# Routing layer norm of two attention stages: squares, sums and scaling by block on ScalarE

## The edit

The routing norm no longer makes a centred tile `r_xc`. ScalarE squares each of the eight blocks of an image from `state` with the negated mean as bias, and writes each block's sum to `r_sqsum`. VectorE keeps the sums, the mean and the variance, and multiplies `r_negmean` by `r_rstd` into a new `r_shift`. ScalarE then makes `r_xn` block by block from `state`, with `r_rstd` as scale and `r_shift` as bias. On ScalarE the squares stay in unit 4 of the step, and the scaling is in unit 2, behind `copy_xT`.

```diff
--- before.py
+++ after.py
@@ -1172,7 +1172,7 @@
         w = {"q": sb("w_q", [P, 2, P]), "out": sb("w_out", [P, CS]), "sum": sb("w_sum", [P, CS])}
         if own_kv:
             w["k"], w["bias"] = sb("w_k", [P, P]), sb("w_bias", [P, 2])
-        r_xc, r_sq = sb("r_xc", [P, NBLK, C]), sb("r_sq", [P, NBLK, C])
+        r_sq, r_shift = sb("r_sq", [P, NBLK, C]), sb("r_shift", [P, NBLK])
         r_sums, r_negmean, r_sqsum, r_var, r_rstd = (sb(f"r_{k}", [P, NBLK]) for k in ("sums", "negmean", "sqsum", "var", "rstd"))
         r_xn = [sb(f"r_xn{i}", [P, NBLK, C]) for i in range(AHEAD)]
         put_x = r_xn if capacity is None else [sb(f"put_x{i}", [P, NBLK, C + 2]) for i in range(AHEAD)]
@@ -1244,7 +1244,8 @@
             "logits_ps", "logits", "less_best", "expo", "hot", "counts_ps", "counts", "step", "r_idx", "tail"))
         s_put = [sem(f"put{i}") for i in range(AHEAD)]
         s_put_x = sem("put_x")
-        LN_STEPS, NORM_STEPS, SUM_STEPS = 4, 2, 4
+        LN_STEPS, R_STEPS, NORM_STEPS, SUM_STEPS = 4, 2, 2, 4
+        s_r_shift = sem("r_shift")
         PER = NBLK * picks * 16
         CHOICE = 7 * picks
         GATES = 2 + 2 * picks + (2 + picks if picks > 1 else 0)
@@ -1460,29 +1461,19 @@
                     x = tokens(r)
                     if part == 0:
                         wait_apart(dve, s_norm, NORM_STEPS * 2 * (r + 1), s_carrier)
+                        wait_above(dve, s_r_xn, r)
                         dve.tensor_reduce(r_sums[:], x, AX.X, ALU.add).then_inc(s_r_ln, 1)
-                        dve.wait_ge(s_r_ln, r * LN_STEPS + 1)
+                        dve.wait_ge(s_r_ln, r * R_STEPS + 1)
                         dve.tensor_scalar(r_negmean[:], r_sums[:], -1.0 / C, None, ALU.mult).then_inc(s_r_ln, 1)
-                        dve.wait_ge(s_r_ln, r * LN_STEPS + 2)
-                        wait_above(dve, s_r_xn, r)
-                        dve.tensor_tensor(r_xc[:], x, r_negmean[:].unsqueeze(2).to_broadcast([P, NBLK, C]), ALU.add).then_inc(s_r_ln, 1)
                     else:
                         dve.wait_ge(s_r_sq, r + 1)
-                        dve.tensor_reduce(r_sqsum[:], r_sq[:], AX.X, ALU.add).then_inc(s_r_ln, 1)
-                        dve.wait_ge(s_r_ln, r * LN_STEPS + 4)
                         dve.tensor_scalar(r_var[:], r_sqsum[:], 1.0 / C, EPS_LN, ALU.mult, ALU.add).then_inc(s_r_var, 1)
 
             def r_normalize(r, mod, round):
 
                 if there(r):
                     dve.wait_ge(s_r_rstd, r + 1)
-                    if capacity is None:
-                        wait_above(dve, s_put[mod], round * PER)
-                    else:
-                        wait_above(dve, s_put_x, r - 2)
-                    wait_above(dve, s_r_T_ps, r - 2)
-                    dve.tensor_tensor(r_xn[mod][:], r_xc[:], r_rstd[:].unsqueeze(2).to_broadcast([P, NBLK, C]),
-                                      ALU.mult).then_inc(s_r_xn, 1)
+                    dve.tensor_tensor(r_shift[:], r_negmean[:], r_rstd[:], ALU.mult).then_inc(s_r_shift, 1)
 
             def wide(t):
                 return t.unsqueeze(2).to_broadcast(FULL)
@@ -1766,8 +1757,24 @@
 
             def r_square(r):
                 if there(r):
-                    act.wait_ge(s_r_ln, r * LN_STEPS + 3)
-                    act.activation(r_sq[:], r_xc[:], ACT.Square).then_inc(s_r_sq, 1)
+                    act.wait_ge(s_r_ln, r * R_STEPS + 2)
+                    wait_above(act, s_r_var, r)
+                    for b in range(NBLK):
+                        last = act.activation(r_sq[:, b, :], state[:, r * NBLK + b, :], ACT.Square, bias=r_negmean[:, b:b + 1],
+                                              accum_out=r_sqsum[:, b:b + 1])
+                    last.then_inc(s_r_sq, 1)
+
+            def r_normalize(r, mod, round):
+
+                if there(r):
+                    act.wait_ge(s_r_shift, r + 1)
+                    if capacity is None:
+                        wait_above(act, s_put[mod], round * PER)
+                    wait_above(act, s_r_T_ps, r - 2)
+                    for b in range(NBLK):
+                        last = act.activation(r_xn[mod][:, b, :], state[:, r * NBLK + b, :], ACT.Identity, bias=r_shift[:, b:b + 1],
+                                              scale=r_rstd[:, b:b + 1])
+                    last.then_inc(s_r_xn, 1)
 
             def copy_put(m, mod, round):
 
@@ -1822,6 +1829,7 @@
                         exp_logits(n - 3)
                     if v == 2:
                         copy_xT(n + 2, two)
+                        r_normalize(n - 2, *back(mod, round, 2))
                         copy_put(n - 2, *back(mod, round, 2))
                     if v == 3:
                         copy_counts(n - 3)
@@ -1842,6 +1850,7 @@
             steps(act, prologue, step)
             copy_ctx(NIMG - 1, 1)
             for n in range(NIMG, NIMG + 3):
+                r_normalize(n - 2, (n - 2) % AHEAD, (n - 2) // AHEAD)
                 exp_logits(n - 3)
                 copy_counts(n - 3)
                 copy_put(n - 2, (n - 2) % AHEAD, (n - 2) // AHEAD)
```

## The computation

```python
def _ln_t(v, eps=1e-05):
    m = jnp.mean(v, axis=-1, keepdims=True)
    s = jnp.var(v, axis=-1, keepdims=True)
    return (v - m) / jnp.sqrt(s + eps)
...
t = t + _L2_attn_ref(_ln_t(t), ...)
t = t + _L2_ffn_ref(_ln_t(t), ...)      # top 2 of 8 gated experts
t = t + _L3_attn_ref(_ln_t(t), L3_attn_W)
t = t + _L3_ffn_ref(_ln_t(t), ...)      # top 1 of 8 experts, with a capacity
x = _from_tokens(t, x)
```

## Where the time went without the edit

| | before |
|---|---|
| time, median of 3 runs | 3754.37 us (3754.07 to 3757.52) |
| the profiled execution: its time, its span | 3751.88 us, 3750.1 us |
| busy: TensorE, VectorE, ScalarE, GpSimd | 3020.2, 2471.2, 1655.0, 1616.4 us |
| l2a: first to last exponential starts | 1324.7 to 1839.6 us |
| l3a: first to last exponential starts | 2833.5 to 3422.6 us |
| mean granted TensorE clock | 0.913 of full speed |

### Profiler output for the unedited kernel

How to read it: one execution, slowest core, us unless ns; L and a number is a source line. 1 busy time by engine, 2 the same in 40 slices (tenths; PEclk the granted TensorE clock), 3 DMA queues, 4 the chain that set the end, 5 groups by cost and what they waited for, 6 DMA issues and landing times. The chain is left out here.

```text
span 3750.1 us, 87843 instructions
## 1 busy us (share of the span) xinstructions
PE 3020.2 (81%) x30699; PEld 1377.3 (37%) x30699; DVE 2471.2 (66%) x4577; ACT 1655.0 (44%) x2579; POOL 1616.4 (43%) x1964
## 2 busy tenths in 40 slices
PE   5995888888888498888859999999927787786684
PEld 3452444444444233333422222222202333333453
DVE  3665777878877569999834444444426787786564
ACT  0221677767767354444314444444414343343332
POOL 0001566656656204566751111111156567755574
PEclk9997999999999699999859999999958888897897
DMA  1112100000000000000121111111120000000114
GB/s 41 46 42 84 69 14 15 9 15 14 14 9 9 17 1 11 15 15 18 30 62 34 38 34 38 35 36 38 34 36 17 15 20 20 20 11 9 35 41 108
DMA packets 217131, 109.61 MB, mean 29 GB/s; under 512 B 189496, under 2 KB 192861, under 8 KB 216774
## 3 DMA queue, kind: packets, MB, share of 16 engines
q1 hardware_dynamic: 188246, 70.82, 7.8%
q0 software_dynamic: 28528, 34.01, 3.1%
HBM read 56.76 MB, written 51.02 MB: 29 GB/s over the span
## 5 line engine op out<-in xcount | busy, mean ns | idle before, releaser
L2266 DVE TENSOR_TENSOR l2e_h<-l2e_act,l2e_ps 114x512 f32<-114x512 f32 x432 | 296.9, 687 | 475.9 <-ACT l2e_act L2240 475.9
L1034 PE MATMUL dcn_ps_t<-dcn_win,dcn_hat_x 64*32 64x160 f32 x18496 | 494.1, 326 | 33.7 <-DVE dcn_prod L942 25.9
L2291 PE MATMUL l2e_ps<-l2e_xT,l2e_wi 64*114 64x512 f32 x1728 | 466.2, 631 | 0.7 <-ACT l2e_xT L2228 0.7
L2240 ACT ACTIVATE l2e_act<-l2e_ps 114x512 f32<-114x512 f32 x432 | 258.0, 597 | 375.6 <-PE l2e_ps L2291 375.6
L1034 PEld LDWEIGHTS dcn_ps_t<-dcn_win,dcn_hat_x 64*32 64x32 f32 x18496 | 296.9, 108 | 212.3 <-issue 207.5
L1364 POOL DMA_INDIRECT l_x_table<-l2a_r_xn,l2a_r_idx x256 | 280.5, 1096 | 76.3 <-issue 76.3
L1342 POOL DMA_INDIRECT l3a_got<-l_y_table,l3a_idx x256 | 274.1, 1071 | 75.0 <-issue 74.4
L942 DVE TENSOR_TENSOR dcn_prod<-dcn_ps_t,dcn_hat_y 128x640 f32<-128x640 f32 x289 | 236.9, 820 | 98.0 <-PE dcn_ps_t L1034 96.1
L2217 POOL COPY l2e_wi<-l_w_in 128x684 f32 x72 | 54.6, 759 | 568.1 <-PE l2e_ps L2291 560.5
L942 DVE TENSOR_TENSOR dcn_prod_p<-dcn_ps_t,dcn_hat_y 128x640 f32<-128x640 f32 x289 | 237.7, 822 | 85.8 <-PE dcn_ps_t L1034 84.3
L840 POOL TENSOR_TENSOR dcn_two<-dcn_prod_p 128x256 f32<-128x256 f32 x288 | 185.7, 645 | 227.0 <-DVE dcn_prod_p L942 215.4
(11 more groups left out here) (434 smaller groups left out, 5783.1 us busy)
## 6 DMA issues: line engine op xcount, KB each, us to landing
l2e_x<-l_x_table SPq DMA_DIRECT2D x144, 128.0 KB, 2.3
l_y_table<-l2e_y SPq DMA_DIRECT2D x72, 128.0 KB, 1.9
l_x_table<-dcn_zeros POOLq DMA_DIRECT2D x12, 512.0 KB, 9.4
l3e_x<-l_x_table SPq DMA_DIRECT2D x40, 132.0 KB, 2.3
dcn_rows<-rows_by_column SPq DMA_DIRECT2D x17, 256.0 KB, 2.7
front_xin<-in_x_dram SPq DMA_DIRECT2D x8, 512.0 KB, 4.3
rows_by_column<-front_yT SPq DMA_DIRECT2D x32, 128.0 KB, 2.1
l_y_by_token<-dcn_zeros POOLq DMA_DIRECT2D x8, 512.0 KB, 19.2
```

What stands on the lines that cost most here:

```text
L1034: last = pe.matmul(ps_t[u % 2][t * W:(t + 1) * W, r, b * ROOM:b * ROOM + SPAN], hat_x[pk][own, at * W:(at + 1) * W], win[par][own, :, :, a ...
L2240: act.activation(act1[c % 2][0:chunk, :], ps_1[c % 2][0:chunk, :], ACT.Silu).then_inc(s_act, 1)
L2266: dve.tensor_tensor(h[at][0:chunk, :], act1[c % 2][0:chunk, :], ps_3[c % 2][0:chunk, :], ALU.mult).then_inc(s_h, 1)
L2291: last = pe.matmul(ps[c % 2][0:chunk, :], wi[par][half, c * chunk:(c + 1) * chunk], xT[par][half, :], start=True, stop=True)
```

## Expected

First stage: VectorE and TensorE both 93% busy, TensorE waiting for VectorE; later stage: VectorE's order and its rstd wait on the path. Relief 54 less 16 for squares is 38, less 6 about 32 us: 3722 us, range 3698 to 3748.

## Measured

New time over old: 0.9981, so close to no change.

| | before | with the change |
|---|---|---|
| time, median of 20 runs each | 3753.53 us (3748.49 to 3758.91) | 3746.39 us (3742.02 to 3751.57) |
| the profiled execution: its time, its span | 3751.88 us, 3750.1 us | 3745.94 us, 3744.1 us |
| l2a, first to last exponential | 514.9 us | 515.8 us |
| l3a, first to last exponential | 589.1 us | 581.5 us |

The ratio is 0.9981, 95% interval 0.9974 to 0.9988: faster by 7 us, where 32 were forecast. The time lies just inside the range of 3698 to 3748, but the gain is little more than a fifth of the one named. The whole gain is in the later stage; the first has none.

A forecast was written before the change was run, and what follows sets the result against it.

The forecast's parts named there:

- What VectorE is freed of: Both attention stages: VectorE loses three 128x512 passes an image, freeing 1.7 us an image, 54 us over 32 images.
- 6 us off for a TensorE already busy in the first stage: First attention stage: some of VectorE's gain is lost where TensorE is already 93% busy, say 6 us.
- What the work on ScalarE costs: ScalarE, both stages: squares ahead of the logits charged 0.5 us an image, 16 us in all; nothing charged for scalings.
- What a short ScalarE instruction takes: ScalarE: a 128x64 function takes 259 ns, starts about 0.15 us apart, so 1.2 us for eight scalings or squares.
- That TensorE has about as much other work in front of the counts: Scalings stand ahead of the fourth exponential and counts; TensorE has about their 1.2 us of other work there.
- The way to slower: Summed squares take twice as long, small instructions start every 0.3 us; TensorE stalls 2.5 us for 1.7 gained: 3780 us.
- VectorE's wait for GpSimd's rstd in the later stage: Later attention stage: VectorE waits 51.3 us for rstd, which follows its own r_var, so its order lies on that path.
- The chances: Whole kernel: 0.76 for faster by over 0.2%, 0.11 for within 0.2%, 0.13 for slower.

## Looking back

### Why the prediction of the size was wrong

**The main cause.** The change takes three 128x512 passes an image off VectorE, and that relief is worth 47.6 us: with ScalarE's short instructions replaced by one square and one scaling for a whole image (which leaves out the mean and scale of each block and the sum of squares) the kernel took 3705.57 us, against 3753.15 before. But ScalarE's two runs of short instructions take 2.65 us each, not the 1.2 us forecast, and stand ahead of two copies out of a shared PSUM bank for which TensorE waits. That took back 40.8 us, and left 3746.39 us. It is mostly their place in ScalarE's order that costs, not their number: with all of them kept and only moved, the scalings to where ScalarE idled 5.11 us and the squares behind the two copies, the kernel took 3710.05 us, so 36.3 of the 40.8 us came back.

**What VectorE is freed of (forecast: 1.7 us an image, 54 us in all): right.** Its busy time fell by 57.7 us. The forecast took 6 us off for a TensorE already busy in the first stage, which leaves 48, and with ScalarE's short instructions out of the way 47.6 us came through: 22.3 from first to last exponential of the first attention stage, 19.3 in the later one, and the rest outside these two stretches. So this term held. Part of it came by the clock: in the first stage TensorE was busy 460.6 us at a granted clock of 1.00 in place of 466.2 at 0.98, and idled 16.7 us less.

**What the work on ScalarE costs (forecast: 0.5 us an image for the squares, 16 us in all, nothing for the scalings): this term was too small.** It was 40.8 us: 48 - 16 gives the 32 us forecast, and 47.6 - 40.8 gives the 7 us measured. It is counted from the kernel with one square (719 ns) and one scaling (815 ns) an image. The next two points say why.

**What a short ScalarE instruction takes (forecast: 259 ns, starts 0.15 us apart, so 1.2 us for eight): this is the step that failed.** It was taken from an exponential of 128x64, whose row names no tile for scale or bias. A scaling with both took 430 ns and a square with one took 339 ns, and each square brought an accumulator read of 193 ns. On the timeline a scaling, and a square with its read, each hold the engine 0.33 us, so a block of eight is 2.65 us. The Trainium skill, "ScalarE: Activation LUTs", section "What ACT_TABLE_LOAD costs", gives 186 ns + 0.833 ns an element for an instruction with immediate operands, about 93 ns more for each pointer operand, and an overlap of about 93 ns between neighbours. By that, an estimate, a scaling is 186 + 53 + 186 = 425 ns and starts come 0.33 us apart; this trace agrees, with 430 ns and 0.33 us.

**That TensorE has about as much other work in front of the counts: right for 1.2 us, wrong for 2.65.** The kernel before, ScalarE and TensorE, first about the counts and then about the logits (start us, duration us):

```profile
1631.78 0.22 ACT L1799 COPY l2a_counts<-l2a_ps_p 128x72 f32<-128x72 f32 x1
1633.07 1.12 PE L1869 MATMUL l2a_ps_p<-l2a_xnT,l2a_w_k 128*128 128x512 f32 x2
...
1605.48 0.63 ACT L1770 ACTIVATE l2a_r_sq<-l2a_r_xc 128x512 f32<-128x512 f32 x1
1606.00 1.02 ACT L1754 ACTIVATE l2a_probs<-l2a_ps_s 128x1024 f32<-128x1024 f32 x1
1606.91 0.22 ACT L1788 COPY l2a_logits<-l2a_ps_p 128x64 f32<-128x64 f32 x1
1608.10 0.40 PE L1897 MATMUL l2a_ps_p<-l2a_identb,l2a_negmax 128*128 128x128 bf16 x4
```

In the kernel before, ScalarE began its 0.22 us copy of the counts at 1631.78 and TensorE had use for the bank at 1633.07: 1.07 us to spare. A block of 2.66 us less 1.07 is 1.59, and TensorE waited 1.44 us. The logits were copied by 1607.13 and wanted at 1608.10: 0.97 us to spare. The squares are 2.65 us where one square had held the engine for 0.52, that is 2.13 more; less 0.97 is 1.16, and TensorE waited 1.12 us. So both waits follow from the length; by the same sums, an estimate, a block of 1.2 us would have made them 0.1 us and nothing. The 16 us charged for the squares were thus too much for the length forecast, and too little for the real one.

**The way to slower (2.5 us of stall for 1.7 us gained, 3780 us): its mechanism was there, its time was not.** It named starts 0.3 us apart, and an image of the first stage can show 1.44 + 1.12 = 2.56 us of stall. But 2.5 us for each of 32 images is 80 us, and TensorE's waits for counts and logits were 29.7 us in the first stage and 17.6 in the later one, 47.3 in all; the cost in time was 40.8, against a relief of 47.6. How much comes through depends on VectorE: with ScalarE's short instructions added and VectorE's work kept as before, TensorE waited 29.6 us for counts and logits in the first stage, but the stage grew by 16.0 us and the kernel by 19.4. TensorE's waits for the two engines overlap: what it loses to one it partly saves on the other. In the first stage the two met: 22.3 us of relief, 23.2 of cost, and 0.9 us more than before. In the later stage TensorE had more idle time (busy about 75 to 80%), the cost was 11.7 of 19.3, and the remaining 7.6 us are about the measured gain.

**VectorE's wait for GpSimd's rstd in the later stage, said to lie on the path: it stayed.** It was 59.6 us in 13 waits before and 57.9 us in 12 after, 4.6 and 4.8 us each, so nothing of the gain is seen there.

**The chances.** Faster by over 0.2% was given 0.76. The kernel is faster, but by 0.19% (interval 0.12 to 0.26%) and not by the 0.9% forecast; that falls, barely, to the outcome given 0.11, a change within 0.2%. That the time lies inside the range of 3698 to 3748 us is owed to the width of the range and not to the sum. Rows that would have told the length better were in the profile of the kernel before (busy us, mean ns | idle before):

```profile
L1719 ACT ACTIVATE l2a_qT<-l2a_ps_p,l2a_w_bias 128x512 f32<-128x512 f32 x32 | 22.0, 688 | 99.0 <-PE l2a_ps_p L1877 99.0
L1726 ACT COPY l2a_xnT<-l2a_ps_p 128x512 f32<-128x512 f32 x16 | 9.4, 586 | 79.1 <-PE l2a_ps_p L1862 79.1
```

A ScalarE instruction that reads its bias from a tile takes 0.69 us on 128x512 where a plain copy takes 0.59, so 0.1 us for such an operand.

### What to carry to other kernels

Work moved to an engine that is less than half busy is free only if it lies where that engine idles. Before such a move, measure for each result that others await behind it how long it had lain ready, and compare that with the length of the block. Cost short instructions by a row with the same operands: here scale, bias and accumulated sum made eight of them 2.65 us, where 1.2 were forecast; and when two engines take turns in holding a third, expect neither relief nor cost to add up.

### What the runs showed of the hardware

- A 128x64 instruction on ScalarE took 259 ns with no tile for scale or bias in its row (the exponential), 339 ns with the bias (square) and 430 ns with scale and bias (scaling).
- The accumulator read took 193 ns by its row, but the next square started 0.33 us after the last one, against 0.24 us from a square to its own read. A summed square is thus as long on the engine as a scaling without a sum.
- In the first stage before the change TensorE waited 1.72 us for VectorE's finished rows until 1444.15 us. From 1446 to 1448 us the granted clock was 0.50, its lower level, and a group of four 128x512 matmuls that took 1.08 us elsewhere took 1.75 us. The granted clock of that whole stage was 0.98, and 1.00 with the change.
